# Hosted edge-network units moved from the counting stage to the convolution, in a four-layer graph network

**Trace summary.** How to read it: one execution, slowest core, us unless ns; L and a number is a source line. 1 busy time by engine, 2 the same in 40 slices (tenths; PEclk the granted TensorE clock), 3 DMA queues, 4 the chain that set the end, 5 groups by cost and what they waited for, 6 DMA issues and landing times. The chain is left out here.

```text
span 9991.3 us, 195768 instructions
## 1 busy us (share of the span) xinstructions
PE 7679.9 (77%) x51013; PEld 5843.0 (58%) x51014; DVE 6039.5 (60%) x12579; ACT 5159.7 (52%) x9232; POOL 3263.0 (33%) x3274
## 2 busy tenths in 40 slices
PE   5999999788699967777777777777777777766664
PEld 3656666777699945555555555555555555554453
DVE  7888988999644544444444444445555555555556
ACT  3666666887577633333333333335555555543443
POOL 0000000000000044444444444444555555555554
PEclk8999999999899988888888888888898899887776
DMA  3333333666466421111111111113555555554544
GB/s 114 138 132 139 137 138 136 219 225 214 142 182 183 129 64 51 49 49 49 49 49 49 51 50 50 49 48 86 152 153 149 148 152 152 153 147 139 144 143 117
DMA packets 627973, 1178.36 MB, mean 118 GB/s; under 512 B 215083, under 2 KB 288220, under 8 KB 608469
## 3 DMA queue, kind: packets, MB, share of 16 engines
q1 hardware_dynamic: 498618, 859.56, 27.0%
q0 software_dynamic: 129280, 317.93, 11.5%
HBM read 900.47 MB, written 276.57 MB: 118 GB/s over the span
## 5 line engine op out<-in xcount | busy, mean ns | idle before, releaser
L2001 POOL DMA_INDIRECT conv_rows<-y_dram,conv_stage x1616 | 1578.0, 976 | 1676.2 <-DVE conv_msgs L2073 839.9
L2253 POOL DMA_INDIRECT att_kv_rows<-kv_dram,att_stage x1616 | 1615.9, 1000 | 1414.0 <-DVE att_msgs L2397 909.3
L695 PE MATMUL conv_part<-conv_msgs,conv_hot 128*128 128x256 f32 x3232 | 962.7, 449 | 806.5 <-ACT conv_hot L671 528.4
L695 PEld LDWEIGHTS conv_part<-conv_msgs,conv_hot 128*128 128x128 f32 x3232 | 688.6, 224 | 948.3 <-issue 728.2
L851 PE MATMUL att_mlp<-mlp_w,mlp_hid 128*128 128x128 f32 x5088 | 757.5, 301 | 417.1 <-issue 306.5
L851 PEld LDWEIGHTS att_mlp<-mlp_w,mlp_hid 128*128 128x128 f32 x5088 | 687.1, 212 | 477.7 <-issue 363.0
L862 ACT ACTIVATE mlp_hid<-conv_mlp,mlp_b 128x512 f32<-128x512 f32 x392 | 257.6, 685 | 1146.9 <-remote 741.5
L235 PE MATMUL count_ps<-count_cols,count_rows 128*128 128x392 bf16 x3920 | 730.0, 331 | 8.7 <-DVE count_cols L201 8.6
L2224 ACT ACTIVATE acc<-att_q_ps 128x512 f32<-128x512 f32 x404 | 239.4, 593 | 956.9 <-DMA kv_dram<-conv_nodes_qkv 639.3
L1974 ACT ACTIVATE conv_hid<-conv_hid_ps 100x512 f32<-100x512 f32 x408 | 240.7, 590 | 896.0 <-PE conv_hid_ps L2010 677.9
L1047 PE MATMUL mean_sum_ps<-wh,mean_turned 128*128 128x129 f32 x4802 | 689.1, 283 | 9.3 <-DVE acc L1001 9.1
(11 more groups left out here) (276 smaller groups left out, 16424.1 us busy)
## 6 DMA issues: line engine op xcount, KB each, us to landing
c_dram<-count_counts SPq DMA_DIRECT2D x392, 392.0 KB, 2.4
mean_counts<-c_dram SPq DMA_DIRECT2D x343, 448.0 KB, 3.4
w_dram<-mlp_w SPq DMA_DIRECT2D x404, 256.0 KB
att_w_rows<-w_dram SPq DMA_DIRECT2D x404, 256.0 KB
soft_counts<-c_dram SPq DMA_DIRECT2D x98, 1024.0 KB, 4.9
mlp_feats<-in_feats SPq DMA_DIRECT2D x405, 192.0 KB
soft_counts<-c_dram SPq DMA_DIRECT2D x49, 1088.0 KB, 5.0
att_lanes<-lo_dram SPq DMA_DIRECT2D x404, 128.0 KB
```

What stands on the lines that cost most here:

```text
L695: ins = nc.tensor.matmul(part, c.hot[:, s, t, :], rows[:, t, :], start=half == 0 and t == 0, stop=half == 1 and t == T - 1)
L2001: pool.indirect_dma_start(rows[:, s, t, :], None, y_dram, bass.IndirectOffsetOnAxis(ap=stage[:, s, t:t + 1], axis=0)).then_inc(gathered[s] ...
L2253: pool.indirect_dma_start(kv_rows[:, s, t, :], None, kv_dram, bass.IndirectOffsetOnAxis(ap=stage[:, s, t:t + 1], axis=0)).then_inc(gathere ...
```

**Timings so far.**

- median of three runs: 10034.95 us (10014.07 to 10052.88)
- the profiled execution: 9993.09 us
- its span: 9991.3 us
- mean granted TensorE clock: 0.886 of full
- TensorE busy, share of the span: 77%
- VectorE, ScalarE, GpSimd busy: 60%, 52%, 33%

**Reference program.**

```python
# layers 0 and 1: attention and mean over neighbours; the kernel does both with a matrix of edge counts
# layer 2 (convolution), for every edge:
h = silu(edge_scalars @ W_fc1 / sqrt(10))
w = h @ W_fc2 / sqrt(100)
edge_feat = ...                       # products of w, y[edge_src] and edge_sh: 256 numbers
sums = segment_sum(edge_feat, edge_dst, n)
# layer 3 (attention), for every edge:
w_ij = mlp(edge_feats, rad) + mlp(chi_scalar, sph)   # 64 or 32 -> 256 -> 128, silu; depends on inputs alone
alpha = (q[dst] * w_ij * k[src]).sum per head / sqrt(16) * cutoffs
out = segment_sum(alpha * v[src], dst) / 16
```

**Modification.** Counting hosts one unit in each round and no longer three; a convolution round hosts two and no longer one (98 rounds, as before), so that attention begins at the same unit. In the convolution a hosted unit now has all four hidden chunks in one step (0 or 2) and its whole product in the next (1 or 3), where one unit was spread over four steps. Its bias addition on VectorE follows at step 3 or at step 1 of the next round. One-hots are made two steps ahead, after the convolution's own Silu in ScalarE's step. The stores and loads of the units are placed to match.

```diff
-UB = 3
-COUNT_PAIR0, COUNT_PAIR1 = {0: 0, 3: 1, 5: 2}, {1: 0, 4: 1, 6: 2}
-COUNT_HALF0, COUNT_HALF1 = {2: 0, 5: 1, 7: 2}, {3: 0, 5: 1, 7: 2}
+UB = 1
+COUNT_PAIR0, COUNT_PAIR1 = {0: 0}, {1: 0}
+COUNT_HALF0, COUNT_HALF1 = {3: 0}, {4: 0}
...
-U_ATT = U_CONV + N_CONV
+U_ATT = U_CONV + 2 * N_CONV
...
# count_edges, sync
-                        if v == 0 and not first:
-                            mlp.store(sp, u - 1)
-                        if v in (4, 6):
-                            mlp.store(sp, u + v // 2 - 2)
-                        if v in (1, 4, 6):
-                            mlp.load_next(sp, u + v // 2 - (v > 1))
+                        if v == 6:
+                            mlp.store(sp, u)
+                        if v == 2:
+                            mlp.load_next(sp, u)
...
# count_edges, vector
-                        if v == 0 and not first:
-                            mlp.vector(nc, dve, UB * i - 1)
-                        if v in (4, 6):
-                            mlp.vector(nc, dve, UB * i + v // 2 - 2)
+                        if v == 5:
+                            mlp.vector(nc, dve, UB * i)
...
# conv_edges, sync
-                    if unit:
-                        mlp.sync_body(sp, U_CONV + i, 1, first)
+                        if unit and s % 2 == 1:
+                            mlp.load_next(sp, U_CONV + 2 * i + s // 2)
+                            if s == 3 or not first:
+                                mlp.store(sp, U_CONV + 2 * i + s // 2 - 1)
...
# conv_edges, scalar
-                def body(i, unit):
+                def body(i, unit, last=False):
                     for s in range(S):
-                        lane_hot(nc, act, c, s, S * i + s)
 
                         act.wait_ge(w_done, S * i + s + 1)
                         silu(S * (i + 1) + s, s)
+                        if s < 2 or not last:
+                            lane_hot(nc, act, c, (s + 2) % S, S * i + s + 2)
                         if unit:
-                            mlp.scalar_step(nc, act, U_CONV + i, s, 1)
+                            mlp.scalar_step(nc, act, U_CONV + 2 * i, s, 2)
...
# conv_edges, tensor
-                            mlp.tensor_step(nc, pe, U_CONV + i, s, 1)
+                            mlp.tensor_step(nc, pe, U_CONV + 2 * i, s, 2)
...
# conv_edges, vector
-                        if unit:
-                            mlp.vector_step(nc, dve, U_CONV + i, s, 1, first)
+                        if unit and s == 3:
+                            mlp.vector(nc, dve, U_CONV + 2 * i)
+                        elif unit and s == 1 and not first:
+                            mlp.vector(nc, dve, U_CONV + 2 * i - 1)
```

More of the change, by code:

```diff
@@ L275, in _, with body @@
             def _(sp):
-                def body(i, first):
+                def body(i):
                     u = UB * i
@@ L290, in _ @@
                     sp.sem_inc(c.stored[s], 16)
[L291 to L294, removed]
+                with sp.Fori(0, NK // VB) as i:
+                    body(i)
                 for s in range(4):
@@ L356, in _ @@
                     count_measure(nc, dve, c, at, NK // VB - 1, v)
-                mlp.vector(nc, dve, UB * (NK // VB) - 1)
 def best_edge(nc, c, ident, best, s2_rows, top):
@@ L1974, in silu @@
                     nc.scalar.activation(hid[:, s], hid_ps[0:100], ACT.Silu, scale=10 ** -0.5).then_inc(hid_done, 1)
-                def body(i, unit):
+                def body(i, unit, last=False):
                     for s in range(S):
-                        lane_hot(nc, act, c, s, S * i + s)
                         act.wait_ge(w_done, S * i + s + 1)
                         silu(S * (i + 1) + s, s)
+                        if s < 2 or not last:
+                            lane_hot(nc, act, c, (s + 2) % S, S * i + s + 2)
                         if unit:
-                            mlp.scalar_step(nc, act, U_CONV + i, s, 1)
+                            mlp.scalar_step(nc, act, U_CONV + 2 * i, s, 2)
                 for g in range(S):
                     silu(g, g)
+                for g in range(2):
+                    lane_hot(nc, act, c, g, g)
                 with act.Fori(0, N_CONV) as i:
                     body(i, True)
-                with act.Fori(N_CONV, NI) as i:
+                with act.Fori(N_CONV, NI - 1) as i:
                     body(i, False)
+                body(NI - 1, False, True)
             @block.gpsimd
```

**Outcome.** Slower: a run takes 7.2% more time than it did.

The kernel after the change takes 10738.5 us (median of 10 runs, 10699.83 to 10763.85); the kernel before took 10015.89 us beside it (9971.97 to 10052.88). The ratio is 1.072, with a 95% interval from 1.069 to 1.074: 7.2% slower, outside the range of the prediction.

A forecast was written before the change was run, and what follows sets the result against it. Counting was taken as bound by TensorE, then VectorE; a convolution round as TensorE's work plus waits. From 10035 us, less 170 in counting and 40 in the convolution, came about 9825 us, range 9610 to 10110.

The forecast's parts named there:

- Counting: Counting stage: with 98 hosted units gone VectorE sets the pace, 1650 to about 1480 us, 170 us saved.
- One-hots made two steps earlier take the idle time away, so the second unit fits: Convolution: 8.3 us a round of TensorE waits before segment sums goes; 23.9 + 6.9 = 30.8 us a round.
- The wait between the halves of a unit's hidden layer is 1.5 us: Convolution's hosted units: each stalls 1.5 us between halves, as in attention; 3 us a round, making 33.8 us.
- A TensorE kept busier spends less time at the low clock: Convolution: 33.8 us a round at clock 0.85, 30 us at the full level; 31.7 us taken.
- the lower level has hardly any matmul: Convolution: the part of a round at 1.2 GHz was said to hold hardly any matmul; no size given.
- The way to the other side: Convolution: clock still falls each round, about 35.5 us a round, 10195 us in all; slower by over 0.5%: chance 0.24.

**Why the prediction was wrong.**

**Main cause.** A unit of the hosted network that leaves counting saves 1.7 us there, and in the convolution it costs 9.4 us. Counting went from 1641 to 1471 us for 98 units fewer, the convolution from 3245 to 4165 us for 98 more. I forecast 31.7 us for a round of the convolution with two units, after 32.1 with one, as 8 us of TensorE's idle time were to go; the round takes 41.2 us. Most of that idle time was not room but a delay: while GpSimd issues the indirect gathers that fetch the source nodes' rows, TensorE's signals come late, ScalarE answers late, and TensorE stands; with the gathers taken out the idle time is 2.2 us a round and not 8.2. The delay stayed when the second unit came.

Four runs show it. With the gathers taken out, a round takes 23.7 us with one unit and 31.3 us with two; with them it takes 32.1 us with one and, on two chips, 41.2 and 39.9 us with two. So the second unit adds 7.6 us even where nothing holds the signals up: its 6 to 7 us of matmuls and its wait for Silu. On chips where the kernel before takes 9811 to 9813 us, the gathers cost 700 us in the kernel before and 889 us in the changed one, 6.9 and 8.8 us a round. On such chips the change costs 776 us with the gathers and 587 us without, so the second unit's own time is the bulk of the loss. The forecast of 31.7 us is close to the round without the gathers' hold, 31.3 us.

**Counting: right.** The step said that VectorE would set the pace and 170 us would go. 170 us went, VectorE is busy for 95% of the stage, and its wait ahead of the one-hots fell from 128 us in 1400 to 55 us in 1300.

**"One-hots made two steps earlier take the idle time away, so the second unit fits": the step that failed.** The profile put 353 of 517 us of idle time down to the one-hots, and I took that for their price. The one-hots were late because ScalarE, which makes them, was waiting for TensorE's signals, and those are held up while GpSimd issues gathers: after the change 95% of the signals of the units' products come more than 0.5 us late, and with the gathers taken out not one. TensorE's idle time only went from 8.2 to 7.4 us a round, and moved to the wait between the halves of a unit's hidden layer. Putting the one-hots back to their old place makes the kernel 211 us faster, since in the new place they stand between the held-up signal and the Silu that TensorE needs.

**"The wait between the halves of a unit's hidden layer is 1.5 us": right alone, wrong here.** TensorE does the hidden layer in two halves, and the second needs ScalarE's Silu of the first. I took the price of that wait from attention. Without gathers it is 1.35 us. With them it is 3.7 us, twice a round, because the signal comes late and one-hots of 1.9 us go first.

**"A TensorE kept busier spends less time at the low clock": wrong.** The forecast took a round of 33.8 us at a clock of 0.85 down to 31.7 for this. But the clock granted was 0.81. TensorE stands idle before each second half and falls to 1.2 GHz twice a round; before the change, in the round that was read, it fell once. Without gathers the level is 0.99 with one unit and 0.93 with two. That the lower level has hardly any matmul was also misread: before the change, the sums that ended such an idle stretch took 3.78 us, and 1.89 us at the full level.

```profile
5000.20 1.89 PE L695 MATMUL conv_part<-conv_msgs,conv_hot 128*128 128x256 f32 x8
...
5021.35 3.78 PE L695 MATMUL conv_part<-conv_msgs,conv_hot 128*128 128x256 f32 x8 [9.87 <-ACT conv_hot L671]
```

So about half of what the gathers add to a round with two units is slower matmuls: on like chips TensorE is busy for 32.7 us of it with the gathers and for 28.6 us without, and idle for 7.2 and 2.7 us.

**The way to the other side.** I gave it 10195 us, from the idle time that attention has with two units in a round. The direction was right, the size too small: 35.5 us a round against 41.2. TensorE's busy time was put at 30.8 us and is 33.9, as the clock fell; its idle time was put at 4.5 us and is 7.4. That the new place of index loads in SyncE's program would tie gathers to the unit was not seen at all; with them put ahead of the units' loads and stores the kernel is 286 us faster, so that order is a part of the loss.

**Open.** That the signals are late with gathers and not without them is shown; why, and whether GpSimd's issuing or the transfers do it, was not tried. Nor was the kernel with both repairs, index loads first and the unit's Silu first, or with two units spread over four steps each, as the one unit was before.

**What to carry to other kernels.**

Before moving work into an engine's idle time, ask what ends that idle time, and whether the delay would still be there with the work in place; idle time in which engines wait for each other's late answers is not room. Price a guest at both places by what the stage gives back, not by its own busy time: here a unit of 6 to 7 us was worth 1.7 us in one stage, since another engine took over the pace, and cost 9.4 us in the other. When a wait's releaser is named, look whether the releaser itself had been kept waiting, and compare the end of a matmul with the start of whoever waits for it.

**What the runs showed of the hardware.**

While GpSimd issues a series of indirect gathers, TensorE's semaphore updates are late by several microseconds (after the change 4.85 us in the median for the units' products; before it 7.5 us where VectorE sat waiting for an edge product), though its matmuls go on being issued at their usual spacing. Most of the late ones come together within about 2 us of the series' end. The updates of ScalarE and VectorE are not seen to be held: before the change TensorE began the sums within 0.13 us of the later of the one-hots and the message in all 196 cases where it had to wait for them, and after it the second half of a unit's hidden layer within 0.06 us of the Silu in all 196. In stages without gathers, and in the convolution of both kernels once its gathers are taken out, no update of TensorE is more than 0.5 us late.

The Trainium skill (SBUF — State Buffer, Who interferes with whom) says that a DMA never contends with a compute engine and that TensorE never waits for anyone there. That is about the memory's ports; no run here tells through which path the hold comes, but in this kernel, with gathers and TensorE in one loop, the gathers cost 6.9 us a round before the change.

The same kernel differed between chips: the kernel before by 2%, the kernel after by 1.4%, though counting took 1470 to 1472 us in every run with one unit.
